# Graph attention kernel on one core: second layer's attention sums in three rounded-half products, leaky output by ScalarE

### Which function is being tuned?

```python
h = maximum(layernorm(x), 0)
# layer 1, 4 heads, and layer 2, one head; softmax over the source nodes
e    = where(mask, leaky_relu(asrc[:, :, None] + adst[:, None, :], 0.2), NEG_INF)
attn = softmax(e, axis=1)
out  = einsum('bsdh,bshf->bdhf', attn, xl)        # xl = h @ W
h    = elu(layer1(h) + b1);  x = x + layer2(h) + b2
# layer 3
h    = maximum(layernorm(x), 0);  Wh = h @ W3
att3 = softmax(where(adj > 0, leaky(s_i + s_j), -9e15), axis=1)
x    = x + leaky(einsum('bij,bjf->bif', att3, Wh), 0.2)
```

### Which lines change?

`prob2` (weights) and the scaled features of layer 2 are each split into a rounded half and the remainder; the sums are made of three products (high x high, high x low, low x high) with 260 columns, for two destination chunks at a time. ScalarE rounds, VectorE makes the features' remainder and GpSimd the weights'. The row `q2` is spread after the third sum of layer 3; the leaky output is one `Prelu` of ScalarE in place of a scaling by ScalarE and a maximum by VectorE. VectorE's statistics of the next graph move to the start of the step. The ELU is written in place.

```diff
 # TensorE
+            def sum2(s, d, p):
+                use, k = SUMS.use(s, "sum2", d)
+                if p == 0 and older(use):
+                    pe.wait_ge(sums_free, use - 1)
+                for c in range(NC):
+                    if d == 0 and p == 0:
+                        pe.wait_ge(hi2_made, s.back.n * NC + (c + 1))
+                        pe.wait_ge(y2_made, s.back.n * NC + (c + 1))
+                    if d == 0 and p == 1:
+                        pe.wait_ge(y2_lo_made, s.back.n * NC + (c + 1))
+                    if d == 0 and p == 2:
+                        pe.wait_ge(lo2_made, s.back.n * NC + (c + 1))
+                    weight, y = ((prob2_hi, y2_hi), (prob2_hi, y2_lo), (prob2_lo, y2_hi))[p]
+                    last = nc.tensor.matmul(sums_b[k][:, 0:DIM + 4], weight[:, c, d * P:(d + 1) * P], y[:, c, :],
+                                            start=(p == 0 and c == 0), stop=(p == 2 and c == NC - 1))
...
                 if s.tail:
                     sum3(s, 1)
                     sum3(s, 2)
+                if s.back:
+                    spread_row(s, "q2", sc2.q, q_made[1], s.back.n + 1)
+                if s.tail:
                     sum3(s, 3)
...
+                if s.front and s.t != 0:
+                    spread_q1(s, 1)
+                if s.front:
+                    head(s, 0, 0)
...
                 if s.front:
                     head(s, 0, 1)
-                if s.back:
-                    sum2(s, 0)
-                if s.front:
                     spread_q1(s, 2)
                 if s.back:
-                    for d in range(1, NC):
-                        sum2(s, d)
+                    for a in range(2):
+                        for p in range(3):
+                            for j in range(2):
+                                sum2(s, 2 * a + j, p)
 # VectorE
+            def lesser2(s, c):
+                dve.wait_ge(y2_made, s.back.n * NC + (c + 1))
+                nc.vector.scalar_tensor_tensor(out=y2_lo[:, c, :], in0=xl2[:, c, :], scalar=low2[:, c, :],
+                                               in1=y2_hi[:, c, :].bitcast(F32), op0=ALU.mult, op1=ALU.subtract
+                                               ).then_inc(y2_lo_made, 1)
...
-                if s.tail:
-                    leaky_sums(s, 0)
-                    leaky_sums(s, 1)
-                if s.back:
-                    weights(s, s.back, "q2", 0, 1, sc2, prob2, range(0, 2))
+                if s.back:
+                    weights(s, s.back, "q2", 0, 1, sc2, prob2)
+                if s.tail:
+                    dve.wait_ge(sums_free, SUMS.use(s, "sum3", 1)[0] + 1)
                 if s.front and s.back:
                     head_out(0, 0, SUMS.use(s, "head0", 0))
                 if s.back:
-                    weights(s, s.back, "q2", 0, 1, sc2, prob2, range(2, 4))
+                    lesser2(s, 0)
+                    lesser2(s, 1)
                 if s.front and s.back:
                     head_out(0, 1, SUMS.use(s, "head0", 1))
+                if s.back:
+                    lesser2(s, 2)
+                    lesser2(s, 3)
+                if s.front and s.back:
                     head_weights(s, 1, range(0, 2))
                 if s.back:
                     layer_out(s, 0)
                 if s.front and s.back:
                     head_weights(s, 1, range(2, 4))
                 if s.back:
                     layer_out(s, 1)
 # ScalarE
+            def scale2(c):
+                nc.scalar.activation(y2_hi[:, c, :], xl2[:, c, :], ACT.Copy, scale=low2[:, c, :]).then_inc(y2_made, 1)
+            def hi2(s, c):
+                act.wait_ge(prob_full[1], s.back.n * NC + (c + 1))
+                nc.scalar.copy(prob2_hi[:, c, :], prob2[:, c, :]).then_inc(hi2_made, 1)
...
+                if s.back:
+                    score_exps(s.back, 1, sc2, low2[:])
                     act.wait_ge(r_made[1], s.back.n + 1)
+                    scale2(0)
+                    scale2(1)
+                if s.tail:
+                    leaky_out(s, 0)
+                    leaky_out(s, 1)
+                if s.back:
+                    scale2(2)
+                    scale2(3)
                     for c in range(NC):
-                        nc.scalar.activation(xl2[:, c, 0:DIM], xl2[:, c, 0:DIM], ACT.Copy,
-                                             scale=xl2[:, c, DIM:DIM + 1]).then_inc(y2_made, 1)
+                        hi2(s, c)
 # GpSimd
+            def lesser2(s, c):
+                pool.wait_ge(hi2_made, s.back.n * NC + (c + 1))
+                nc.gpsimd.tensor_tensor(prob2_lo[:, c, :], prob2[:, c, :], prob2_hi[:, c, :].bitcast(F32), ALU.subtract
+                                        ).then_inc(lo2_made, 1)
...
+                    features1(range(HEADS) if s.t == 0 else range(1))
...
+                if s.back:
+                    for c in range(NC):
+                        lesser2(s, c)
+                if s.front and s.back:
+                    features1(range(1, HEADS))
```

More of the change, by code:

```diff
@@ L176, in gat_block @@
         y1 = sb("y1", [P, NC, HEADS, HEAD_DIM + 1])
-        xl2 = sb("xl2", [P, NC, DIM + 2])
+        xl2 = sb("xl2", [P, NC, DIM + 4])
+        y2_hi = sb("y2_hi", [P, NC, DIM + 4], F32R)
+        y2_lo = sb("y2_lo", [P, NC, DIM + 4], F32R)
+        low2 = sb("low2", [P, NC, 1])
         xl3 = sb("xl3", [P, NC, DIM + 2])
@@ L181, in gat_block @@
         prob2 = sb("prob2", [P, NC, NODES])
+        prob2_hi = sb("prob2_hi", [P, NC, NODES], F32R)
+        prob2_lo = sb("prob2_lo", [P, NC, NODES], F32R)
         prob3 = sb("prob3", [P, NC, NODES])
@@ L185, in gat_block @@
         ez = [sb(f"ez_{s}", [P, NC, HEAD_DIM]) for s in range(2)]
-        elu = [sb(f"elu_{s}", [P, NC, HEAD_DIM]) for s in range(2)]
         h2T = [sb(f"h2T_{i}", [P, HEADS, NODES], F32R) for i in range(2)]
@@ L193, in gat_block @@
         rz3 = sb("rz3", [P, NC])
-        small = sb("small", [P, NC, DIM])
         o = sb("o", [P, NC, DIM])
@@ L256, in gat_block @@
         y1_made = sem("y1_made")
-        y2_made = sem("y2_made")
+        y2_made, y2_lo_made = sem("y2_made"), sem("y2_lo_made")
+        hi2_made, lo2_made = sem("hi2_made"), sem("lo2_made")
         y3_made = sem("y3_made")
@@ L264, in gat_block @@
         rz3_made = sem("rz3_made")
-        small_made = sem("small_made")
         out_made = sem("out_made")
@@ L316, in _ @@
             nc.gpsimd.memset(minus_ones[:], -1.0)
+            nc.gpsimd.memset(xl2[:, :, DIM + 2:DIM + 4], 1.0)
             nc.gpsimd.memset(ident[:], 0.0).then_inc(pool_settled, 1)
@@ L347, in lesser, with features1 @@
                                         ).then_inc(lo_made, 1)
+            def features1(heads):
+                for h in heads:
+                    nc.gpsimd.tensor_tensor(
+                        y1[:, :, h, 0:HEAD_DIM], xl1[:, :, h * HEAD_DIM:(h + 1) * HEAD_DIM],
+                        y1[:, :, h, HEAD_DIM:HEAD_DIM + 1].to_broadcast([P, NC, HEAD_DIM]), ALU.mult
+                    ).then_inc(y1_made, 1)
+            def lesser2(s, c):
+                pool.wait_ge(hi2_made, s.back.n * NC + (c + 1))
+                nc.gpsimd.tensor_tensor(prob2_lo[:, c, :], prob2[:, c, :], prob2_hi[:, c, :].bitcast(F32), ALU.subtract
+                                        ).then_inc(lo2_made, 1)
             def step(s):
-                if s.t == 0:
+                if s.after:
                     rstd(s.after, 0, norm1)
@@ L353, in step @@
                     pool.wait_ge(r_made[0], s.front.n + 1)
[L354 to L358, removed]
+                    features1(range(HEADS) if s.t == 0 else range(1))
                 if s.t == 0:
                     split_w2_w3()
-                if s.after and s.t != 0:
-                    rstd(s.after, 0, norm1)
+                if s.back:
[3 more added lines that the diff above has]
+                    features1(range(1, HEADS))
                 if s.tail:
-                    if s.tail.n > 0:
-                        pool.wait_ge(out_stored, s.tail.n * 16)
                     for a in range(2):
@@ L369, in step @@
                         at = slice(2 * a, 2 * a + 2)
-                        nc.gpsimd.tensor_tensor(o[:, at, :], small[:, at, :], xb[s.tail.slot][:, at, :], ALU.add
+                        nc.gpsimd.tensor_tensor(o[:, at, :], o[:, at, :], xb[s.tail.slot][:, at, :], ALU.add
                                                 ).then_inc(out_made, 1)
@@ L447, in elu_turned, with leaky_out @@
                 turned_hi(s, f"elu{h}", 0, h2T, h)
-            def low_sums(s, a):
+            def leaky_out(s, a):
                 use, b = SUMS.use(s, "sum3", a)
+                if a == 0:
+                    act.wait_ge(sums_free, use)
+                    if s.tail.n > 0:
+                        act.wait_ge(out_stored, s.tail.n * 16)
                 act.wait_ge(sums_full, use + 1)
-                nc.scalar.activation(small[:, 2 * a:2 * a + 2, :], sums_b[b][:].rearrange("p (c f) -> p c f", c=2),
```

(88 more changed lines are left out.)

### Where does the old version spend its time?

One profiled execution on the slowest core, in us unless ns is written; L12 is line 12 of the kernel. 1 busy time (PEld: TensorE's weight loads), 2 busy tenths in 40 slices (PEclk: granted clock), 3 DMA queues, 4 the chain that ended last, 5 costly groups with the idle time before them and its releaser, 6 DMA issues.

```text
span 893.7 us, 17044 instructions
## 1 busy us (share of the span) xinstructions
PE 853.5 (96%) x6333; PEld 800.6 (90%) x6333; DVE 693.2 (78%) x1827; ACT 506.3 (57%) x1138; POOL 366.3 (41%) x377
## 2 busy tenths in 40 slices
PE   8889999999999999999999999999999999999864
PEld 8888999999999999999999999999999999999753
DVE  5838788797878879787887978787897878778523
ACT  3444756657475665746566574657557465754522
POOL 1633345444434544443454444245443434542211
PEclk9999999999999999999999999999999999999977
DMA  6010111011111101111110111111001110000000
GB/s 218 25 48 25 48 48 46 3 48 49 48 48 48 48 4 46 48 50 48 48 49 15 35 48 48 49 48 48 26 25 48 49 48 25 1 24 2 0 24 23
DMA packets 26816, 36.34 MB, mean 41 GB/s; under 512 B 864, under 2 KB 18160, under 8 KB 26736
## 3 DMA queue, kind: packets, MB, share of 16 engines
q1 hardware_dynamic: 26736, 35.27, 12.1%
HBM read 26.88 MB, written 8.39 MB: 39 GB/s over the span
## 4 chain that ended last, share of the span: by engine, by line
PE 80%; DVE 14%; issue 2%; ACT 2%; POOL 1%; DMA 0%; POOLq 0%; DVEq 0%
PE sums L1067 42%; PE proj L1033 27%; DVE prob L733 6%; PE rows L1050 4%; DVE hn L913 3%; DVE z L749 2%; PE turn L1086 2%; PE turn L1019 2%; PE turn L1122 2%; PE rows L1042 1%; DVE elu L760 1%; ACT xl L404 1%; DVE rz L747 1%; DMA x_in<-in_x 0%; DVE halves L669 0%
## 5 line engine op out<-in xcount | busy, mean ns | idle before, releaser
L1067 PE MATMUL sums<-y,prob 128*128 128x129 f32 x2048 | 258.0, 278 | 5.7 <-DVE prob L733 4.0
L1067 PEld LDWEIGHTS sums<-y,prob 128*128 128x128 f32 x2048 | 242.3, 192 | 14.9 <-DVE prob L733 7.7
L1067 PE MATMUL sums<-xl,prob 128*128 128x256 f32 (+1 forms) x1024 | 234.4, 382 | 6.7 <-DVE prob L778 5.0
L733 DVE SCALAR_TENSOR_TENSOR prob<-rows,r,mask 128x512 f32<-128x512 f32 x320 | 223.6, 743 | 2.4 <-PE rows L1050 2.3
L1067 PEld LDWEIGHTS sums<-xl,prob 128*128 128x128 f32 x1024 | 190.1, 191 | 35.0 <-issue 5.6
L1033 PE MATMUL proj<-w,hT 128*128 128x264 f32 (+2 forms) x1152 | 157.8, 293 | 3.7 <-POOL hT L346 3.0
L1033 PEld LDWEIGHTS proj<-w,hT 128*128 128x128 f32 x1152 | 147.2, 194 | 6.3 <-POOL hT L346 3.4
L346 POOL TENSOR_TENSOR hT<-whole,hT 128x512 fp32r<-128x512 f32 x62 | 78.1, 1281 | 167.9 <-ACT hT L419 167.9
L404 ACT COPY xl<-proj 128x258 f32<-128x258 f32 (+2 forms) x256 | 95.2, 372 | 65.0 <-PE proj L1033 62.2
L355 POOL TENSOR_TENSOR y<-xl,y 128x512 f32<-128x512 f32 x64 | 71.4, 1146 | 139.2 <-ACT y L432 139.2
L346 POOL TENSOR_TENSOR h2T<-whole,h2T 128x512 fp32r<-128x512 f32 x64 | 82.2, 1284 | 79.4 <-ACT h2T L419 79.3
(11 more groups left out here) (99 smaller groups left out, 1027.9 us busy)
## 6 DMA issues: line engine op xcount, KB each, us to landing
adj_in<-in_adj SPq DMA_DIRECT2D x16, 1024.0 KB, 5.1
x_in<-in_x SPq DMA_DIRECT2D x16, 512.0 KB, 3.8
out_x<-o SPq DMA_DIRECT2D x16, 512.0 KB, 2.8
prob<-in_L_gnn_W SPq DMA_DIRECT2D x1, 512.0 KB, 4.9
xl<-in_L_gnn_W SPq DMA_DIRECT2D x1, 512.0 KB, 7.4
xl<-in_L_gnn_W SPq DMA_DIRECT2D x1, 256.0 KB, 7.6
bias<-in_L_gnn_b SPq DMA_DIRECT2D x1, 256.0 KB, 7.5
bias<-in_L_gnn_b SPq DMA_DIRECT2D x1, 128.0 KB, 7.3
```

The costliest lines, as they stand in the source:

```text
L733: nc.vector.scalar_tensor_tensor(out=into[:, c, :], in0=rows_b[k][:], scalar=sc.r[:, c, i:i + 1], in1=mask[b.slot][:, c, :], op0=ALU.max, ...
L1067: last = nc.tensor.matmul(sums_b[k][:, j * n:(j + 1) * n], weight[:, c, d * P:(d + 1) * P], y(c), start=(c == 0), stop=(c == NC - 1))
```

### How long did it take before?

| | before |
|---|---|
| median of 3 runs | 897.23 us |
| profiled execution: time, and span of its core | 895.54 us, 893.7 us |
| TensorE matmul busy | 853.5 us (96%) |
| VectorE busy | 693.2 us (78%) |
| ScalarE busy | 506.3 us (57%) |
| GpSimd busy | 366.3 us (41%) |
| granted TensorE clock, mean | 0.981 |
| share of the chain that ended last | TensorE 80%, VectorE 14% |

### Faster or slower?

Slower: a run takes 6.4% more time than it did.

| | before | after |
|---|---|---|
| median, 4 runs each | 897.98 us | 955.57 us (954.62 to 956.72) |
| ratio, 95% interval | | 1.0644 (1.0622 to 1.0666) |
| profiled execution: time, span | 895.54 us, 893.7 us | 955.03 us, 953.1 us |
| TensorE matmul busy | 853.5 us (96%) | 861.8 us (90%) |
| VectorE busy | 693.2 us (78%) | 737.9 us (77%) |

The kernel is 57.6 us slower, far outside the range that was given. First the waits of TensorE over the whole run: what waited, on what, us in total, times, longest.

A forecast was written before the change was run, and what follows sets the result against it. The prediction took TensorE and VectorE both to set the pace where the change acts; per step -1.1 + 1.6 + 0.8, about +1.3 us, over 16 steps +21 us, gave 918 us, range 892 to 931 us.

The forecast's parts named there:

- The direction: Whole kernel: slower by over 0.3%, chance 0.75; within 0.3%, 0.07; faster by over 0.3%, 0.18.
- the wait for GpSimd's remainder: Layer 2's first pair of sums: GpSimd's four subtractions end 3.5 us after sums could begin; TensorE stands about 0.8 us.
- The term that was mis-sized: VectorE, at its limit in layer 2's stretch, trades half of the q2 weights (1.4 us) for remainders of like cost.
- The read-out of two banks in a row: Layer 2's paired sums: VectorE's two read-outs with head 1's weights between leave TensorE standing about 1.6 us a step.
- The products: Layer 2's sums on TensorE: 48 products take 5.8 us against 6.95 us in fp32, saving 1.1 us a step.
- The strongest way to the other side: Layer 2: readouts and remainders come in time behind TensorE's work, most of 1.1 us stays, about 882 us; faster, chance 0.18.

### Why was the prediction wrong?

The forecast was 918 us, slower by 20 us; measured were 955.57 us against 897.98 us, slower by 57.6 us. The direction held. The size failed, and so did the account of what sets it.

**Main cause.** The split puts four remainders of layer 2's features on VectorE in the stretch where VectorE already works almost without a gap, and there the four take 4.1 us in place of 1.7 us, because GpSimd makes the remainders of the weights at the same time. These are the windows from about VectorE's first read-out of head 0 to the place where TensorE next waits for weights of VectorE, before and after the change (columns: start and end; length; busy time and instructions of PE, PEld, DVE, ACT, POOL; granted clock; DMA share; GB/s):

```profile
593.53:613.62 20.09, 19.93 (x146) 18.54 (x145) 19.69 (x51) 9.45 (x17) 8.03 (x10) 1.00 0.17 54
```

```profile
631.88:655.18 23.30, 19.82 (x162) 18.58 (x161) 22.42 (x52) 10.73 (x20) 19.51 (x18) 1.00 0.16 46
```

The stretch grew by 3.2 us, nearly all of the 3.3 us by which a step of the pipeline grew at full clock (51.9 to 55.2 us), and VectorE's work in it by 2.7 us. Moved, with nothing left out, to a spot where VectorE and GpSimd both stood, the same four remainders took 1.7 us together, the step fell from 55.2 to 53.4 us and the time to 934.15 us, 21.4 us of the 57.6. With that and with both read-outs of the pair in a row it was 920.10 us, 35.5 us of the 57.6. With the whole split undone it was 893.78 us. What is left between 920.10 us and there, some 22 to 26 us, is told below under the wait for GpSimd's remainder.

**Why VectorE and GpSimd slow each other.** The remainder reads two tensors from SBUF, and GpSimd's subtraction reads SBUF too. In the changed kernel 61 of the 64 remainders started while a GpSimd operation ran, and each of them ended 0.28 to 0.29 us after that operation had ended, so that one took 0.48 to 1.50 us by where in the operation it started; the other three took 0.48 us. In the kernel with GpSimd's remainder left out, a pair of VectorE's remainders that fell beside GpSimd's 2.37 us bias addition took 2.06 us, and the next pair, with GpSimd at rest, 0.88 us. VectorE's weights, whose first input lies in PSUM, took 1.40 us for two chunks beside GpSimd and away from it. The Trainium skill, in "SBUF — State Buffer", section "Who interferes with whom", says that a VectorE instruction with two SBUF inputs contends with a GpSimd instruction that reads SBUF, that the ports they share are an exclusive lock, and that the order of issue decides who is blocked. The traces agree: the remainders are held to the end of the GpSimd operation, and GpSimd's subtraction grew too, from 1.28 to 1.40 us, and was back at 1.28 us once the remainders had been moved.

**The term that was mis-sized.** The prediction said that VectorE "trades half of the q2 weights (1.4 us) for remainders of like cost" (the q2 weights are those of layer 2's attention). The four remainders cost 4.0 us of the chain of waits, 2.6 us more than the 1.4 us. No row of before gives that form, but one was there to warn: VectorE's ELU, 128x512 from two SBUF inputs, mostly takes 0.68 to 0.70 us (min/median/max in ns):

```profile
L760 DVE SCALAR_TENSOR_TENSOR elu<-ez,z x64: 678/691/1330, 36.4 to 827.3; 128x512 f32<-128x512 f32 x64
```

The longest, 1.33 us, ran beside a GpSimd subtraction. By VectorE's work alone the 2.6 us are most of the 3.3 us that a step grew.

**The read-out of two banks in a row.** TensorE does stand where the prediction put it, 1.18 us for the second read-out and 0.30 us for the first (forecast 1.6 us). But that stand is not what ends last. With the two read-outs put together most of it was gone (0.3 us was left), and the step fell by 0.3 us only, and by nothing once the remainders had been moved, since VectorE had the same work to do. The prediction had named VectorE as being at its limit and then added up the idle time of TensorE.

**The wait for GpSimd's remainder.** The prediction let GpSimd's four subtractions end 3.5 us after the sums could begin, where two products take 2 us, and put 0.8 us of standing a step for it; these two numbers would leave 1.5 us, and the way to 0.8 us is not given. The end was right: it came 3.3 us after the first sum began. The wait was not: TensorE stood 0.6 us for GpSimd in the whole run, as VectorE's last remainder came 0.3 us later still. With VectorE's remainders moved away and both read-outs in a row, TensorE did not stand for GpSimd either: its subtractions ended 0.24 us before the first product that uses them started. Two other costs set that kernel's step of 53.4 us. The pair order completes its first sum behind 20 products, so VectorE's first read-out started 2.94 us after the first product; with one destination after the other it is 12 products, and it started 1.89 us after. And VectorE's ELU ran into GpSimd's output addition, which comes behind the subtractions, 1.39 in place of 0.68 us. These are 1.05 and 0.7 us, which by the two traces add up to the whole of the difference to the 51.6 us of the kernel without GpSimd's remainder and with one destination after the other (890.69 us). That kernel changed both the work and the order, and none changed the order alone: with it the sums would want GpSimd's remainder sooner, so what the order gives back while GpSimd's work stays is open.

**The clock.** The prediction had no term for it. In four of the thirteen steps from the third on, the granted clock fell from 2.4 to 1.2 GHz for some 3 us after TensorE's stands of 0.3 and 1.2 us, and the step took 56.7 us: 1.5 us each, 6 us in this trace. The other nine steps have the same stands and no fall; what decides it is open. With the remainders moved ahead eleven of thirteen steps had such a dip, 1.2 us each; with the read-outs in a row as well none did, and the time fell from 934.15 to 920.10 us. So the stand for the second read-out did cost time, through the clock. The Trainium skill, in "TensorE: Matmul & The Clock Gate", section "A second HAM failure mode: psum-queue depth-cycling", tells of a kernel whose TensorE paused between groups of matmuls often enough that the clock went back and forth between its two levels. The traces here agree, and TensorE's mean busy share in them was 90% and more.

**The products.** That 48 products take about 5.8 us where the fp32 sums took 6.95 us held: with nothing in their way they lay within 6.1 us. But the 1.1 us a step came back as 0.3 us (51.6 against 51.9 us with fp32 sums), 890.69 against 893.78 us, because VectorE sets the end of that stretch: the chain of waits lies on VectorE for 18 us, from the read-out of head 0 to the weights that TensorE next waits for. So even with these hold-ups out of the way, and GpSimd's remainder left out, the split had some 3 us to give and not 18.

**The account.** Steps at full clock 15 x 3 us, 45 us; dips 6 us; the start of the pipeline and its drain behind these steps 8 us: 59 us of span, by the two traces. The leaky output by ScalarE, the row `q2` spread early and the moved statistics cost nothing to speak of, as the kernel with the split alone undone took 893.78 us. The strongest way to the other side, 882 us, was not met by any kernel here.

### What carries over to other kernels?

When two engines are both near their limit in a stretch, cost a change on each of them alone, and take the larger sum; idle time of the one is not to be added to the work of the other. Before a two-input SBUF operation is given to VectorE, look at what GpSimd does at that moment, and look in the trace for operations of that form beside a busy GpSimd: the range of durations of one line shows it at once. When sums are made in pairs, count the products ahead of the first read-out too, not only the time between the two. Short stands of TensorE that cost nothing by the chain can still cost through the granted clock, so they are worth breaking up or covering.

### What was not expected of the hardware?

- One `scalar_tensor_tensor` of 128x260 with both tensors in SBUF took 479 to 1503 ns in the same kernel, by what GpSimd did; 481 to 491 ns where GpSimd rested. A held one ended 0.28 to 0.29 us after the GpSimd operation beside it.
- A kernel whose TensorE was busy 93% of the span, with stands of 0.3 and 1.2 us less than 1 us apart in each step, was given the low clock for a while in eleven of thirteen steps; with stands of 0.3 and 1.0 us that lie 4 us apart, at the same 93%, in none. The changed kernel has two more stands in each step (0.9 and 1.0 us), and had the low clock in four.
